# The FFN stage of a graph kernel: ScalarE evicts, a DMA accumulates, VectorE takes one subtraction

## The edit

`x1` of a group is stored to the output during the main stage, two steps after the group, on SyncE's queue. In the FFN stage ScalarE, not VectorE, evicts the product with its scale into the place of `x1` in SBUF, and GpSimd's DMA queue adds that to the output in DRAM. `q_abs` and the rounder are bf16 where they were fp32; ScalarE's scale now holds the factor 2^20, so the rounder is a maximum alone. VectorE subtracts the second half of the columns, GpSimd the first. TensorE's order stays.

```diff
+    ROUND_UP = float(2 ** 20)
...
-        q_abs = [h[:, 2 * p:2 * p + 2, :].rearrange("p a b -> p (a b)") for p in range(2)]
+        q_abs = [h[:, p, :].bitcast(BF16) for p in range(2)]
...
-        q_rounder = [H[p][:, :, :].rearrange("p a b -> p (a b)").bitcast(FP32) for p in range(2)]
+        q_rounder = [H[p][:, 0:2, :].rearrange("p a b -> p (a b)").bitcast(BF16) for p in range(2)]
...
+            def store_x1(g):
+                sp.wait_ge(x1_done, TILES * (g + 1))
+                sp.dma_start(out_dram[g], x1[:, g, :, :]).then_inc(x1_stored, 16)
...
+                if live(n - 2):
+                    store_x1(n - 2)
                 if live(n):
                     for t in range(TILES):
                         transpose_r_hi(n, t)
...
-            for g in range(G):
-                sp.wait_ge(y_done, g + 1)
-                sp.dma_start(out_dram[g], x1[:, g, :, :]).then_inc(out_stored, 16)
-            sp.wait_ge(out_stored, 16 * G)
+            for g in range(G - 2, G):
+                store_x1(g)
+            sp.wait_ge(x1_stored, 16 * G)
...
-            for n in range(G):
-                pool.wait_ge(q_sum_done, n + 1)
-                wait(pool, y_psum, n - 1)
-                for k in range(DT):
-                    part = slice(C * k, C * (k + 1))
-                    nc.gpsimd.tensor_tensor(qT[n % 2][:, k, :], q_sum[n % 2][:, part], q_rounder[n % 2][:, part], ALU.subtract).then_inc(q_done, 1)
+            for n in range(G + 2):
+                if live(n):
+                    pool.wait_ge(q_sum_done, n + 1)
+                    wait(pool, y_psum, n - 1)
+                    nc.gpsimd.tensor_tensor(qT[n % 2][:, 0, :], q_sum[n % 2][:, 0:C], q_rounder[n % 2][:, 0:C], ALU.subtract).then_inc(q_low_done, 1)
+                if live(n - 2):
+                    pool.wait_ge(y_done, n - 1)
+                    nc.gpsimd.dma_start(out_dram[n - 2], x1[:, n - 2, :, :], accum_op=ALU.add).then_inc(out_added, 16)
+            pool.wait_ge(out_added, 16 * G)
...
-            for n in range(G):
+            def ffn_abs(n):
                 act.wait_ge(vT_psum, n + 1)
                 wait(act, q_rounder_done, n - 1)
                 nc.scalar.activation(q_abs[n % 2], vT_banks[n % 2].rearrange("p k c -> p (k c)"), ACT.Abs,
-                                     scale=ffn_scale[:, 4:5]).then_inc(q_abs_done, 1)
+                                     scale=ffn_scale[:, 8:9]).then_inc(q_abs_done, 1)
+
+            def ffn_out(n):
+                if n == 0:
+                    act.wait_ge(x1_stored, 16 * G)
+                act.wait_ge(y_psum, n + 1)
+                nc.scalar.activation(x1[:, n, :, :].rearrange("p k d -> p (k d)"), y_banks[n % 2].rearrange("p b c -> p (b c)"), ACT.Copy,
+                                     scale=ffn_scale[:, 7:8]).then_inc(y_done, 1)
+
+            for n in range(G + 2):
+                if live(n):
+                    ffn_abs(n)
+                if live(n - 2):
+                    ffn_out(n - 2)
...
                 if live(n):
                     dve.wait_ge(q_abs_done, n + 1)
-                    wait(dve, q_done, DT * (n - 1))
-                    nc.vector.tensor_scalar(q_rounder[par], q_abs[par], ROUND_FLOOR, ROUND_SCALE, ALU.max, ALU.mult).then_inc(q_rounder_done, 1)
+                    wait(dve, q_low_done, n - 1)
+                    wait(dve, q_high_done, n - 1)
+                    nc.vector.tensor_scalar(q_rounder[par], q_abs[par], ROUND_FLOOR * ROUND_UP, None, ALU.max).then_inc(q_rounder_done, 1)
                     dve.wait_ge(q_rounder_done, n + 1)
                     nc.vector.scalar_tensor_tensor(q_sum[par], vT_banks[par].rearrange("p k c -> p (k c)"), ffn_scale[:, 4:5],
                                                    q_rounder[par], ALU.mult, ALU.add).then_inc(q_sum_done, 1)
-                if live(n - 2):
-                    dve.wait_ge(y_psum, n - 1)
-                    row = x1[:, n - 2, :, :].rearrange("p k d -> p (k d)")
-                    nc.vector.scalar_tensor_tensor(row, y_banks[par].rearrange("p b c -> p (b c)"), ffn_scale[:, 7:8], row,
-                                                   ALU.mult, ALU.add).then_inc(y_done, 1)
-
-            for n in range(G + 2):
+                    dve.wait_ge(q_sum_done, n + 1)
+                    wait(dve, y_psum, n - 1)
+                    nc.vector.tensor_tensor(qT[par][:, 1, :], q_sum[par][:, C:2 * C], q_rounder[par][:, C:2 * C], ALU.subtract).then_inc(q_high_done, 1)
+
+            for n in range(G):
                 ffn_step(n)
...
             def product(g):
-                pe.wait_ge(q_done, DT * (g + 1))
+                pe.wait_ge(q_low_done, g + 1)
+                pe.wait_ge(q_high_done, g + 1)
                 wait(pe, y_done, g - 1)
```

More of the change, by code:

```diff
@@ L122, in adjacency_gnn_then_fp8_ffn @@
         w2_sum, w2_neg_mean = small(DT), small(DT)
-        ffn_scale = small(8)
+        ffn_scale = small(12)
         early_v = v[:, G - 8:G - 2, :, :].rearrange("p g k d -> p (g k d)")
@@ L222, in adjacency_gnn_then_fp8_ffn @@
         row_amax_done, row_amax_T, ffn_scales_done = sem("row_amax_done"), sem("row_amax_T"), sem("ffn_scales_done")
-        vT_psum, q_abs_done, q_rounder_done, q_sum_done, q_done = (
-            sem("vT_psum"), sem("q_abs_done"), sem("q_rounder_done"), sem("q_sum_done"), sem("q_done"))
-        y_psum, y_done, out_stored = sem("y_psum"), sem("y_done"), sem("out_stored")
+        vT_psum, q_abs_done, q_rounder_done, q_sum_done, q_low_done, q_high_done = (
+            sem("vT_psum"), sem("q_abs_done"), sem("q_rounder_done"), sem("q_sum_done"), sem("q_low_done"), sem("q_high_done"))
+        y_psum, y_done, x1_stored, out_added = sem("y_psum"), sem("y_done"), sem("x1_stored"), sem("out_added")
         block = ctx.enter_context(nc.Block())
@@ L841, in _ @@
             link(nc.vector.reciprocal(ffn_scale[:, 3:4], ffn_scale[:, 2:3]))
+            nc.vector.tensor_scalar(ffn_scale[:, 8:9], ffn_scale[:, 3:4], FP8_MAX, ROUND_UP, ALU.mult, ALU.mult).then_inc(ffn_scales_done, 1)
             nc.vector.tensor_scalar(ffn_scale[:, 4:5], ffn_scale[:, 3:4], FP8_MAX, None, ALU.mult).then_inc(ffn_scales_done, 1)
-            dve.wait_ge(ffn_scales_done, 1)
+            dve.wait_ge(ffn_scales_done, 2)
             link(nc.vector.reciprocal(ffn_scale[:, 5:6], ffn_scale[:, 4:5]))
```

## The computation

```python
x = x + gnn(layernorm(x), adj, ...)          # x1 in the kernel
v = layernorm(x)
x_scale = 448 / max(amax(abs(v)), 1e-12)      # one scale for the whole tensor
x_fp8 = clip(v * x_scale, -448, 448).astype(float8_e4m3fn)
w_fp8 = clip(weight.T * w_scale, -448, 448).astype(float8_e4m3fn)
out = x + (x_fp8 @ w_fp8.T) * (1 / x_scale / w_scale)
```

## Where the time went without the edit

| | us |
|---|---|
| median of 3 runs | 519.0 (518.8 to 520.44) |
| profiled execution, its own time | 517.88 |
| its span | 516.1 |
| last matmul of the main stage ends | about 446.4 |
| first absolute value of the FFN stage starts | 455.89 |
| VectorE busy in 475 to 485 us | 9.89 of 10 |
| GpSimd busy there | 9.17 of 10 |
| TensorE busy there, granted clock | 6.20 of 10, 1.00 |
| ScalarE busy there | 3.35 of 10 |
| DMA share there | 0.40, 157 GB/s |

### Its profile

One profiled execution on the slowest core, in us unless ns is written; L12 is line 12 of the kernel. 1 busy time (PEld: TensorE's weight loads), 2 busy tenths in 40 slices (PEclk: granted clock), 3 DMA queues, 4 the chain that ended last, 5 costly groups with the idle time before them and its releaser, 6 DMA issues.

```text
span 516.1 us, 9900 instructions
## 1 busy us (share of the span) xinstructions
PE 453.2 (88%) x3485; PEld 329.4 (64%) x3485; DVE 406.8 (79%) x1106; ACT 297.5 (58%) x643; POOL 380.4 (74%) x381
## 2 busy tenths in 40 slices
PE   3578999999999999999999999999999996746663
PEld 2325676776766767676867777777777764634441
DVE  4787777879798888888888797978887763569995
ACT  1358475766665756565857676675848583143330
POOL 3469687877787878787878787878797753149994
PEclk9878999999999999999999999999999998869996
DMA  8728465654454546474656556373524211003444
GB/s 289 212 51 194 108 136 136 114 142 104 121 126 125 121 117 131 107 139 89 153 111 142 151 95 172 75 174 74 153 53 72 52 43 41 1 0 137 163 161 192
DMA packets 111553, 61.63 MB, mean 119 GB/s; under 512 B 103808, under 2 KB 104704, under 8 KB 109456
## 3 DMA queue, kind: packets, MB, share of 16 engines
q1 hardware_dynamic: 110624, 59.79, 46.9%
q10 hardware_dynamic: 880, 1.21, 0.8%
HBM read 27.43 MB, written 8.39 MB: 69 GB/s over the span
## 4 chain that ended last, share of the span: by engine, by line
PE 64%; DVE 21%; ACT 6%; issue 4%; DMA 3%; POOL 1%; ACTq 0%; POOLq 0%; SPq 0%; DVEq 0%
PE banks L878 7%; PE banks L930 6%; PE banks L947 6%; PE banks L948 6%; PE banks L949 6%; PE banks L931 5%; PE banks L955 4%; PE banks L956 4%; PE banks L957 4%; PE banks L965 4%; PE banks L966 4%; PE banks L978 3%; PE banks L977 3%; DVE x L859 3%; DVE r_parts L854 3%
## 5 line engine op out<-in xcount | busy, mean ns | idle before, releaser
L362 POOL TENSOR_TENSOR r_parts<-h,r_parts 128x512 f16<-128x512 f32 x64 | 75.7, 1185 | 26.8 <-ACT r_parts L452 24.9
L437 ACT ACTIVATE v<-x,rows 128x256 f32<-128x256 f32 x64 | 34.7, 591 | 67.9 <-POOL rows L354 67.9
L947 PE MATMUL banks<-w_hi,rT_hi 128*128 128x256 f16 x256 | 70.5, 276 | 3.0 <-DMA rT_lo<-r_parts 3.0
L948 PE MATMUL banks<-w_lo,rT_hi 128*128 128x256 f16 x256 | 70.6, 276 | 0.0
L949 PE MATMUL banks<-w_hi,rT_lo 128*128 128x256 f16 x256 | 70.5, 275 | 0.0
L358 POOL TENSOR_TENSOR rT_lo<-rT_hi,rT_lo 128x512 f16<-128x512 f32 x32 | 37.4, 1167 | 37.4 <-ACT rT_lo L442 37.4
L965 PE MATMUL banks<-rT_lo,H 128*128 128x256 f16 x256 | 58.5, 278 | 2.3 <-POOL rT_lo L358 2.3
L878 PE MATMUL banks<-u_hi,H 128*128 128x257 f16 x256 | 58.0, 285 | 2.2 <-DVE H L599 2.2
L966 PE MATMUL banks<-rT_lo,H 128*128 128x256 f16 x256 | 58.4, 277 | 0.0
L930 PE MATMUL banks<-HT,m_hi 128*128 128x512 f16 x128 | 50.4, 394 | 8.0 <-DVE m_lo L609 7.6
L424 ACT ACTIVATE m_hi<-banks,rows 128x256 f16<-128x256 f32 x64 | 28.9, 472 | 48.7 <-DVE rows L605 48.7
(11 more groups left out here) (159 smaller groups left out, 1219.3 us busy)
## 6 DMA issues: line engine op xcount, KB each, us to landing
v<-in_adj_dram SPq DMA_DIRECT2D x16, 1024.0 KB, 5.9
x<-in_x_dram SPq DMA_DIRECT2D x16, 512.0 KB, 6.5
out_dram<-x SPq DMA_DIRECT2D x16, 512.0 KB, 2.6
v<-in_L_gnn_W_dram SPq DMA_DIRECT2D x2, 512.0 KB, 11.7
rT_hi<-r_parts SPq DMA_TRANSPOSE x64, 3.1
rT_lo<-r_parts SPq DMA_TRANSPOSE x64, 2.4
b_all<-in_L_gnn_b_dram ACTq DMA_DIRECT2D x1, 256.0 KB, 6.7
v<-in_L_gnn_gamma_dram ACTq DMA_DIRECT2D x1, 256.0 KB, 7.6
```

The lines of the kernel that those rows point to most:

```text
L362: nc.gpsimd.tensor_tensor(r_lo[:, t, :], h[:, t, :], r_hi[:, t, :], ALU.subtract).then_inc(r_lo_done, 1)
L947: nc.tensor.matmul(dst, rT_hi[:, t, k, :], w2_hi[:, k, :], start=(k == 0), stop=False)
L948: nc.tensor.matmul(dst, rT_hi[:, t, k, :], w2_lo[:, k, :], start=False, stop=False)
```

## Forecast, written ahead of the run

VectorE bounds the FFN stage at 3.23 us a group; afterwards a loop of queues, 6.1 us for two groups, 3.0 a group, saves 3 to 4 us over 15 periods, tail about even: 516.0 us, between 511 and 524.

## On the chip

The kernel now needs 1.5% more time.

The kernel became slower: 526.23 us (median of 4 runs, 525.73 to 528.11) against 518.9 us for the kernel before on the same chip. The ratio is 1.0146, 95% interval 1.0109 to 1.0183, about 7.3 us more.

A forecast was written before the change was run, and what follows sets the result against it.

The forecast's parts named there:

- The loop through the queues: FFN stage: absolute value, rounder, sum, transposes, product, eviction, next absolute value of that parity; 6.1 us for two groups.
- VectorE's relief: FFN stage: VectorE loses the 1.28 us add, gains a 0.6 us subtraction; needs about 2.2 us a group, not 3.23.
- The terms of TensorE: In the FFN loop: transposes and the product behind them, overlapped, 2.0 us.
- of the sum: In the FFN loop: VectorE's sum takes 1.2 us.
- of ScalarE: In the FFN loop: absolute value 1.12 us and eviction of the product 1.15 us.
- The rounder at an estimated 0.4 us: In the FFN loop: VectorE's bf16 rounder takes 0.4 us, half of 0.73.
- The tail "about even": Kernel end: 1.3 us GpSimd subtraction gone, 1.89 us cold product stays, last accumulating DMA adds GpSimd's issue and some 2 us.
- The way to a slower end that was named: FFN stage: accumulating DMA takes 4 us a group on GpSimd or the queue, about 530 us; slower overall had chance 0.28.
- The early stores hidden in the main stage: Main stage: early stores of x1 should hide there, because TensorE is the limit; no cost in us given.

## Review

### Why the prediction was wrong

The forecast was 516.0 us, in a range of 511 to 524; the kernel took 526.23. The main cause: the accumulating DMA on GpSimd's queue ends 9.4 us after the last eviction, where the plain store ended 3.1 us after the last add. With a plain store on SyncE's queue in its place (which leaves out the addition of `x1`) the kernel took 520.67 us, ratio 1.0047 instead of 1.0146. That is about 5.1 of the 7.3 us lost. The second cause: the loop of waits that paces the stage did not get shorter, because VectorE's bf16 rounder waited for GpSimd's subtraction. With GpSimd's subtraction cut to one column as well (which leaves out most of its half of the rounding) the kernel took 512.59 us.

**The loop through the queues: right in its path, wrong in one term.** The forecast said that VectorE's relief would not come through whole, because absolute value, rounder, sum, transposes, product and eviction form a loop of two groups, about 6.1 us long. The chain of waits after shows exactly that path, at 6.69 us. The terms of TensorE (1.09 + 0.89 for an estimated 2.0), of the sum (1.29 for 1.2) and of ScalarE held.

**The rounder at an estimated 0.4 us: the failed term.** The size was right for the instruction alone (0.43 to 0.44 us) and wrong in place, 1.17 us. It was halved from the fp32 rounder's 0.73 us, without a term for what runs beside it. The change puts VectorE's own subtraction between the sum and the next rounder, and GpSimd's subtraction, released by the same sum, does not run beside VectorE's: it takes 1.65 us and ends 1.02 us after VectorE's 0.69 us. The rounder comes in that time and waits in turn. With GpSimd's subtraction cut to one column, the rounder took 0.44 us, the loop 5.96 us, and the stage from its first absolute value to its last eviction 51.2 instead of 59.1 us. So the rounder alone is indeed shorter in bf16, and its gain was lost to the neighbour: a steady period took 3.345 us against 3.23 before, where the forecast had 3.0.

The sign stood in the trace of the kernel before. At the start of its stage the third rounder came beside a half of GpSimd's subtraction and took 1.53 us, where the first took 0.69 (timelines of VectorE and of GpSimd: start, length in us, what):

```profile
462.34 1.53 DVE L852 TENSOR_SCALAR H<-h 128x1024 f32<-128x1024 f32 x1 [1.29 <-ACT h L555]
```

```profile
462.04 1.27 POOL L404 TENSOR_TENSOR HT<-r_parts,H 128x512 bf16<-128x512 f32 x1
```

In its steady part GpSimd paid: its second half, beside a rounder, took 1.72 us against the 1.27 above, and GpSimd was not what the stage waited for.

**The tail "about even": the failed step with the larger price.** The forecast gave the last accumulating DMA GpSimd's issue and some 2 us more than the plain store, and set 1.3 us of GpSimd subtraction saved at the end against it. Measured, the tail grew by 6.4 us. GpSimd starts to issue 0.28 us after the eviction and takes 0.86 us; the transfer runs at about 197 GB/s, so 512 KB take about 2.7 us; the two groups before it, issued from 513.41 on, are still in the queue; and some 2.5 us pass after the traffic ends. A plain store on GpSimd's queue has nearly the same silence (2.2 us) and SyncE's store a short one (0.9 us), so it goes with the queue and not with the addition; why, no run shows. Of the subtraction saved, 0.8 us came: from the end of the last sum to the last product it took 2.6 us before, with two halves on GpSimd, and 1.8 after, with one that takes 1.64 us beside VectorE's (GpSimd's timeline before, then after):

```profile
507.27 2.49 POOL L404 TENSOR_TENSOR HT<-r_parts,H 128x512 bf16<-128x512 f32 x2 [0.28 <-DVE r_parts L854]
```

```profile
511.81 1.64 POOL L409 TENSOR_TENSOR HT<-r_parts,H 128x512 bf16<-128x512 f32 x1 [0.87 <-DVE r_parts L878]
```

**The way to a slower end that was named came close, by another road.** The forecast's rival was that issuing and adding would take 4 us a group, 530 us in all. The issue took 0.86 us and the addition about 3.2 us of the DMA engines a group, just under the loop's 3.345 us; with the plain store the loop was the same. So the queue did not set the pace, but it ran 0.97 full, and with the faster loop (5.96 us for two groups) the accumulating DMA still ended 9.7 us after the last eviction.

**The early stores hidden in the main stage: right.** First to last add of `x1` took 377.1 us before and 376.8 after, while the DMA share rose from 0.53 to 0.65 between 130 and 340 us.

**What stays open.** In the profiled execution 1.6 us were lost ahead of the FFN stage, in setup code that the change does not touch. A setup instruction of VectorE on 4 columns took 2.36 us there and 0.23 before, and it ended together with a GpSimd add that started 0.01 us ahead of it. The kernel with one column and the accumulating DMA shows the same 2.36 us; in the three with a plain store the instruction was done before the add began and took 0.23. Whether that is chance, and how often it happens in executions without a profile, is not shown. The other three executions of the changed kernel were 1.6 to 2.4 us shorter, which would fit an instruction that did not wait.

### What to carry to other kernels

When work is moved between VectorE and GpSimd, or an instruction is made faster by a narrower type, price it with what the other of the two runs at that moment: look for instructions whose end follows the neighbour's end. An accumulating DMA frees an engine from an add, but at the end of a kernel it is paid in full, in issue, transfer, backlog and completion; compare the packets' time of a group with the period before counting the engine's time as gain. Keeping the last groups on an engine's add and a plain store should avoid that tail; it was not tried here.

### What the runs showed of the hardware

VectorE and GpSimd take turns for these instructions. The setup instruction on 4 columns and the GpSimd add beside it, from VectorE's and GpSimd's timelines of the changed kernel:

```profile
45.18 2.36 DVE L759 TENSOR_SCALAR rows<-rows 128x4 f32<-128x4 f32 x1
```

```profile
45.17 2.35 POOL L328 TENSOR_TENSOR u<-u,b_all 128x1024 f32<-128x1024 f32 x1
```

They end together at 47.52 to 47.54, so the size of the waiting instruction is no protection. VectorE's sum, which reads one input from PSUM, took 1.28 us on average in both kernels: in the steady part of the kernel before it ran beside GpSimd's second half, after the change behind GpSimd's subtraction. The Trainium skill, "SBUF — State Buffer", section "Who interferes with whom", says that the two share a port pair held for a whole instruction, that VectorE's single-input instructions in a two-port fast mode and its instructions with two SBUF inputs (against a GpSimd instruction that reads SBUF) need it, and that whoever comes second blocks. By that rule the rounder, VectorE's subtraction and GpSimd's would exclude each other and the sum would not be touched; the trace agrees, with 1.17 against 0.43 us for the rounder and 1.28 us for the sum. The wait is not quite of the whole length: the waiting rounder ends 0.28 us after GpSimd, less than the 0.43 it takes alone.

Adding in the DMA costs 2.4 times the packet time of storing (3.20 against 1.32 us for 512 KB). With the engines full, it moved 197 GB/s against 406 for plain stores, by the table by stretch of the kernel with the store on SyncE's queue:

```profile
508.00:509.00 1.00, 0.00 (x0) 0.00 (x0) 0.86 (x2) 1.00 (x2) 1.00 (x1) 1.00 1.01 406
```

The Trainium skill, "Collectives: The Full Stack", section "The bandwidth ceiling: the fold count and why AG ≠ RS ≠ AR", explains for collectives that a reducing transfer goes at half the rate because it reads two sources; here the direction and about the size agree, 197 against 406 GB/s. But no run shows a second read: the pages of the profile count 27.43 MB read from HBM with the addition and without it.
